# Attention of two streams: the order of the rows, of the turned maxima and of stream 1's last row

**Profiler page.** One profiled execution on the slowest core, in us unless ns is written; L12 is line 12 of the kernel. 1 busy time (PEld: TensorE's weight loads), 2 busy tenths in 40 slices (PEclk: granted clock), 3 DMA queues, 4 the chain that ended last, 5 costly groups with the idle time before them and its releaser, 6 DMA issues.

```text
span 1535.0 us, 25098 instructions
## 1 busy us (share of the span) xinstructions
PE 1332.5 (87%) x9968; PEld 945.0 (62%) x9968; DVE 1063.6 (69%) x2882; ACT 789.7 (51%) x1179; POOL 222.1 (14%) x228
## 2 busy tenths in 40 slices
PE   0899987899889998889979999788997999878995
PEld 0667765656557666666647667565655677656663
DVE  4777864478787776358877778447778778644676
ACT  3555653455455655355636645535555546534662
POOL 3001000042121010004321010003412010000003
PEclk9999999999989998899989999999998999979998
DMA  4000000000000000000000000000000000000000
GB/s 175 0 1 1 1 8 22 2 1 1 7 21 1 1 0 28 2 2 1 1 7 22 1 1 8 21 2 1 1 8 21 1 1 1 8 8 2 1 1 15
DMA packets 13681, 15.67 MB, mean 10 GB/s; under 512 B 2158, under 2 KB 10748, under 8 KB 13436
## 3 DMA queue, kind: packets, MB, share of 16 engines
q1 hardware_dynamic: 12508, 8.82, 1.9%
q10 hardware_dynamic: 1056, 5.24, 0.9%
HBM read 11.97 MB, written 2.10 MB: 9 GB/s over the span
## 4 chain that ended last, share of the span: by engine, by line
PE 47%; DVE 34%; ACT 11%; POOL 3%; issue 3%; DVEq 0%; POOLq 0%
PE ps L488 15%; PE ps L483 10%; DVE stats L1003 4%; ACT kf L913 4%; PE ps L493 4%; DVE xn L1023 4%; PE ps L494 4%; DVE sa L1105 2%; DVE sbb L1094 2%; PE ps L607 2%; ACT L834 2%; POOL rstd L432 2%; PE ps L478 2%; PE ps L596 2%; PE ps L611 2%
## 5 line engine op out<-in xcount | busy, mean ns | idle before, releaser
L432 POOL TENSOR_TENSOR rstd<-veps,HALF 128x4 f32<-128x4 f32 x96 | 105.2, 1096 | 1227.5 <-DVE veps L1015 1066.0
L499 PE MATMUL ps<-CONST 128*128 128x128 f32 x1552 | 191.9, 281 | 0.0
L499 PEld LDWEIGHTS ps<-CONST 128*128 128x128 f32 x1552 | 187.0, 198 | 1.7 <-issue 1.5
L797 ACT ACTIVATE hp<-ps,VECS 128x512 f32<-128x512 f32 x64 | 49.7, 777 | 262.7 <-PE ps L478 262.7
L488 PE MATMUL ps<-mr,WE 128*128 128x512 f32 x256 | 132.9, 601 | 2.7 <-ACT mr L937 2.7
L1055 DVE TENSOR_REDUCE smax<-ps 128x16 f32<-128x2048 f32 x32 | 73.3, 2291 | 86.1 <-PE ps L573 86.1
L483 PE MATMUL ps<-W,kf 128*128 128x128 f32 x1024 | 125.2, 275 | 0.0
L488 PE MATMUL ps<-mk,W 128*128 128x512 f32 x256 | 120.6, 616 | 4.6 <-DVE mk L1038 4.6
L483 PEld LDWEIGHTS ps<-W,kf 128*128 128x128 f32 x1024 | 119.5, 192 | 3.0 <-issue 3.0
L1276 DVE SCALAR_TENSOR_TENSOR x<-ps,gt,x 128x128 f32<-128x128 f32 x352 | 98.9, 343 | 16.1 <-PE ps L483 15.9
L493 PE MATMUL ps<-hp,W 128*128 128x512 f32 x192 | 106.4, 637 | 0.9 <-ACT hp L797 0.9
(11 more groups left out here) (172 smaller groups left out, 2622.6 us busy)
## 6 DMA issues: line engine op xcount, KB each, us to landing
W<-wl ACTq DMA_DIRECT2D x4, 832.0 KB, 5.5
x<-xs SPq DMA_DIRECT2D x8, 256.0 KB, 3.3
ctxs<-ctxT SPq DMA_DIRECT2D x8, 256.0 KB, 3.1
kf<-bias_rows SPq DMA_DIRECT2D x8, 256.0 KB, 2.6
out<-xn SPq DMA_DIRECT2D x8, 256.0 KB, 2.3
WE<-we ACTq DMA_DIRECT2D x1, 1536.0 KB, 9.1
ROWB<-rows SPq DMA_DIRECT2D x1, 268.0 KB, 5.4
kf<-wx ACTq DMA_DIRECT2D x1, 192.0 KB, 7.7
```

The lines of the kernel that those rows point to most:

```text
L432: nc.gpsimd.tensor_tensor(rstd[s][:, :], veps[s][:, :], HALF[:, :], ALU.pow).then_inc(sig["rstd"][s], 1)
L499: nc.tensor.matmul(ps[s][:, bank, 0:P], IDENT, IDENT, start=True, stop=True)
```

**Old kernel.**

- time, median of 3 runs: 1535.5 us (1534.83 to 1537.5)
- profiled execution: 1536.8 us, span 1535.0 us
- TensorE (PE) busy: 1332.5 us, 87%
- VectorE (DVE) busy: 1063.6 us, 69%
- ScalarE (ACT) busy: 789.7 us, 51%
- GpSimd (POOL) busy: 222.1 us, 14%
- mean granted TensorE clock: 0.961 of full speed
- chain that ended last: PE 47%, DVE 34%, ACT 11%, POOL 3%, issue 3%

**Computes.**

```python
q = proj(query, Wq, SQ)
k = proj(key, Wk, SKV)
v = proj(value, Wv, SKV)
scores = jnp.einsum('bhqd,bhkd->bhqk', q, k) / np.sqrt(HEAD_DIM)
scores = scores + attention_bias[:, None, None, :]
probs = jax.nn.softmax(scores, axis=-1)
out = jnp.einsum('bhqk,bhkd->bhqd', probs, v)
out = out.transpose(0, 2, 1, 3).reshape(B, SQ, EMBED)
return out @ Wo.T
```

**Patch.** Stream 0's first maximum is taken inside the last channel mix, and its spreading follows two products of that channel mix. Stream 0 then finishes its whole row 0 before stream 1's row 0 is scored; in the loop stream 0 works on row b while stream 1 works on row b - 1. A stream's maxima are turned one weighted product earlier than they are used. Stream 1's last row is computed between stream 0's first expert steps, and its output product comes in unit 1. The unread products after each turned maximum go from 3 to 1, those before the expert units from 8 to 4, and 6 new ones come after the first key scores. ScalarE's exponential table is asked for before stream 1's keys are kept. The amount of real work is the same.

```diff
--- before.py
+++ after.py
@@ -579,7 +579,7 @@
                         pe.wait_ge(sig["s_max"][s], past("s_max", p) + b + 1)
                         nc.tensor.transpose(ps[s][:, 0, 0:P], smax[s][:, :, :].rearrange("p g t -> p (g t)"),
                                             IDENT).then_inc(sig["mT"][s], 1)
-                        keep_turning(s, 3, 3)
+                        keep_turning(s, 3, 1)
 
                     def scores_by_key(s, b):
 
@@ -668,25 +668,6 @@
                         pe.wait_ge(sig["divided"][s], past("divided", p) + 1)
                         token_major(s, hT[s], WXO[:, :], 1).then_inc(sig["attn"][s], 1)
 
-                    keys_and_values(1)
-                    turn_maxima(0, 0)
-                    turned(1)
-                    for b in range(ROWS):
-                        scores_by_key(0, b)
-                        if b == 0:
-                            queries(1)
-                        scores_by_query(1, b)
-                        weighted(0, b)
-                        turn_maxima(1, b)
-                        scores_by_key(1, b)
-                        if b < ROWS - 1:
-                            scores_by_query(0, b + 1)
-                        else:
-                            heads_joined(0)
-                        weighted(1, b)
-                        if b < ROWS - 1:
-                            turn_maxima(0, b + 1)
-                    keep_turning(0, 3, 8)
 
 
                     if p == 0:
@@ -752,15 +733,43 @@
                                                     start=False, stop=True, skip_group_check=True)
                         last.then_inc(sig["z_done"][s], 1)
 
+                    keys_and_values(1)
+                    turn_maxima(0, 0)
+                    scores_by_key(0, 0)
+                    keep_turning(1, 0, 6)
+                    weighted(0, 0)
+                    turned(1)
+                    scores_by_query(0, 1)
+                    queries(1)
+                    scores_by_query(1, 0)
+                    turn_maxima(0, 1)
+                    for b in range(1, ROWS):
+                        scores_by_key(0, b)
+                        turn_maxima(1, b - 1)
+                        weighted(0, b)
+                        scores_by_key(1, b - 1)
+                        if b < ROWS - 1:
+                            scores_by_query(0, b + 1)
+                        else:
+                            heads_joined(0)
+                        weighted(1, b - 1)
+                        if b < ROWS - 1:
+                            turn_maxima(0, b + 1)
+                        scores_by_query(1, b)
+                    keep_turning(0, 3, 4)
+                    turn_maxima(1, ROWS - 1)
                     turned_tokens(0, 0)
+                    scores_by_key(1, ROWS - 1)
                     up(0)
                     router(0, 0)
-                    heads_joined(1)
+                    weighted(1, ROWS - 1)
                     for q in range(TURNS):
                         j, s, u = turn(q)
                         gate(q)
                         if q < TURNS - 1:
                             up(q + 1)
+                        if q == 1:
+                            heads_joined(1)
                         if q:
                             down(q - 1)
                         if u == 2:
@@ -899,11 +908,6 @@
                             nc.scalar.activation(sr[c][:, :], ps[c][:, 0, :], ACT.Sigmoid).then_inc(sig["sig"][c], 1)
 
 
-                    keys_kept(1)
-                    values_kept(1)
-                    tokens_kept(1)
-                    queries_kept(1)
-                    nc.scalar.preload_act_table_set("natural_log_exp_and_others")
                     def exponentials(s, b):
                         act.wait_ge(sig["st_ready"][s], past("st_ready", p) + b + 1)
                         act.wait_ge(sig["bias_loaded"][s], past("bias_loaded", p) + 32)
@@ -922,15 +926,24 @@
                         nc.scalar.activation(hT[s][:, toks], ps[s][:, 0, 0:P], ACT.Identity).then_inc(
                             sig["heads_out"][s], 1)
 
-                    for b in range(ROWS):
-                        for s in both:
-                            exponentials(s, b)
-                            heads_to_sbuf(s, b)
-                            if b == ROWS - 1:
-                                act.wait_ge(sig["heads_out"][s], past("heads_out", p) + ROWS)
-                                nc.scalar.activation(inv[s], inv[s], ACT.Exp, scale=-1.0).then_inc(
-                                    sig["inverse"][s], 1)
-
+                    def inverted(s):
+                        act.wait_ge(sig["heads_out"][s], past("heads_out", p) + ROWS)
+                        nc.scalar.activation(inv[s], inv[s], ACT.Exp, scale=-1.0).then_inc(sig["inverse"][s], 1)
+
+                    nc.scalar.preload_act_table_set("natural_log_exp_and_others")
+                    keys_kept(1)
+                    exponentials(0, 0)
+                    values_kept(1)
+                    heads_to_sbuf(0, 0)
+                    tokens_kept(1)
+                    queries_kept(1)
+                    for b in range(1, ROWS):
+                        exponentials(0, b)
+                        heads_to_sbuf(0, b)
+                        if b == ROWS - 1:
+                            inverted(0)
+                        exponentials(1, b - 1)
+                        heads_to_sbuf(1, b - 1)
 
                     def turned_out(s, j):
                         act.wait_ge(sig["xT"][s], past("xT", p) + 2 * LAYERS + 2 + j)
@@ -962,7 +975,10 @@
                         nc.scalar.activation(wT[s], ps[s][0:WROWS, 2, :], ACT.Identity).then_inc(sig["wT_out"][s], 1)
 
                     turned_out(0, 0)
+                    exponentials(1, ROWS - 1)
                     up_out(0)
+                    heads_to_sbuf(1, ROWS - 1)
+                    inverted(1)
                     for q in range(TURNS):
                         j, s, u = turn(q)
                         silu(q)
@@ -1175,28 +1191,21 @@
                         if time_mix:
                             rows_added(p, s, l)
                         if channel_mix:
+                            if not time_mix:
+                                maxima(0, 0)
                             dve.wait_ge(sig["sig"][c], past("sig", p) + m + 1)
                             dve.wait_ge(sig["cv"][c], past("cv", p) + m + 1)
                             need(c, done(c, nc.vector.tensor_tensor(sr[c][:, :], sr[c][:, :], ps[c][:, 1, :],
                                                                     ALU.mult)))
                             need(c, done(c, nc.vector.tensor_tensor(
                                 x[c][:, :, :], x[c][:, :, :], sr[c][:, :].rearrange("p (b t) -> p b t", t=P), ALU.add)))
+                            if not time_mix:
+                                maxima_to_blocks(0, 0)
                             if m == LAYERS - 1:
                                 need(c, done(c, nc.vector.tensor_tensor(x[c][:, :, :], x[c][:, :, :], x0[c][:, :, :],
                                                                         ALU.add)))
                             variances(c, x, EPS)
 
-
-                    maxima(0, 0)
-                    normed(1, xa, x).then_inc(sig["xn"][1], 1)
-                    maxima_to_blocks(0, 0)
-                    bias_parts(1)
-                    for b in range(ROWS):
-                        if b:
-                            maxima(0, b)
-                            maxima_to_blocks(0, b)
-                        maxima(1, b)
-                        maxima_to_blocks(1, b)
                     def heads_divided(s):
                         dve.wait_ge(sig["inverse"][s], past("inverse", p) + 1)
                         nc.vector.tensor_tensor(hT[s], hT[s], inv[s], ALU.mult).then_inc(sig["divided"][s], 1)
@@ -1296,12 +1305,24 @@
                         round_added(s, j)
                         variances(s, x, RMS_EPS, rms=True)
 
+                    bias_parts(1)
+                    normed(1, xa, x).then_inc(sig["xn"][1], 1)
+                    maxima(0, 1)
+                    maxima_to_blocks(0, 1)
+                    for b in range(1, ROWS):
+                        maxima(1, b - 1)
+                        maxima_to_blocks(1, b - 1)
+                        if b < ROWS - 1:
+                            maxima(0, b + 1)
+                            maxima_to_blocks(0, b + 1)
                     heads_divided(0)
                     heads_added(0)
                     normed(0, xa, x).then_inc(sig["xn"][0], 1)
-                    heads_divided(1)
+                    maxima(1, ROWS - 1)
+                    maxima_to_blocks(1, ROWS - 1)
                     compared(0, 0)
                     routed(0, 0)
+                    heads_divided(1)
                     for q in range(TURNS):
                         j, s, u = turn(q)
```

**Estimate beforehand.** TensorE in the attention and the chain it sits in were taken to set the pace. Entry, loop and ends net 5.4 us in each of four pairs, about 21 us in all, giving 1515 us, range 1502 to 1531.

**After the run.** Change in run time: -1.6%.

The changed kernel takes 1510.05 us, the median of six runs (1507.21 to 1515.15), for 1535.26 us before, now also of six: 25.2 us less. The ratio is 0.9838, 95% interval 0.9818 to 0.9859. The profiled execution took 1507.21 us, with a span of 1505.4 us (1535.0 before) and a mean granted clock of 0.976 (0.961 before); it is the fastest of the six, so the two traces lie somewhat further apart than the medians.

What follows compares the result with a forecast made beforehand.

Steps and rivals of the forecast that it cites:

- the term for the clock: Attention loop: with most fillers gone, the granted clock may fall for a third of the loop, giving about 1545 us.
- entry: Attention entry: first maximum moved into VectorE's idle time, so key scores start 5.6 us earlier in each of four pairs.
- loop: Attention loop: 12.75 us for 12.98 per cycle of two half-rows, only 0.5 us over two cycles; new idle time replaces fillers.
- end: Last attention stretch before the experts: stream 1's moved row lengthens it by about 6.0 us.
- Stream 1's row moved to the end: Ends of the attention: shortens the first stretch by about 5.3 us and lengthens the last by about 6.0 us.

**Why the prediction came out right, and where its sum was short.**

The kernel became 25.2 us faster, 1510.05 us for 1535.26; the forecast was 1515 us, 20.5 us less, with parts that add up to 21.6. The direction, and the reason for most of it, held; the term for the clock was missing.

**Main cause.** Before, TensorE stood idle for 4.27 us at the entry of each attention, until VectorE, busy with the channel mix's sums and variances, got to the first maximum; and it came out of that wait at half its clock. The change puts the maximum into time in which VectorE had nothing to do, and lets stream 0's row 0 run ahead without stream 1's tokens. It takes both: with the early maximum alone the kernel before took 1532.86 us (2.7 us less), and with everything but the early maximum the changed kernel took 1535.17 us (nothing gained by the median). In the traced execution of that last kernel the attention of the four pairs was 21.5 us longer than in the changed one, of 29.3 us that lie between before and after.

**How much is order and how much is clock.** With 14 products that nobody reads put into the old wait, and nothing else moved, the kernel before took 1527.13 us against 1537.32 beside it: 10.2 us, two fifths of the gain, without any reordering. In that kernel and in the changed one the second pair ran at the full clock (granted clock 1.00), so these two pairs, set side by side, show the order without the clock. From the first query scores to the first Silu they took 71.73 and 66.90 us: 4.8 us, or an estimated 19 us in four pairs, which with the 10 of the clock makes up the 29.3. By parts, in us gained in a pair:

| | forecast | first pair, before and after | full clock on both sides |
|---|---|---|---|
| entry: first query scores to stream 0's first key scores | 5.6 | 5.85 | 4.93 |
| on to the key scores of its second row | 5.3 | 5.44 | 4.38 |
| loop: on to the key scores of its last row | 0.5 | -0.17 | 1.32 |
| end: on to the first Silu | -6.0 | -5.78 | -5.80 |
| sum | 5.4 | 5.34 | 4.83 |

**The entry, forecast 5.6 us earlier in each pair: right.** The first key scores start 6.06 us behind the first query scores, for 11.91 before, 5.85 us less. Of these, 0.92 us are the clock's: with the wait filled, and the first maximum just as late, they start at 10.99.

**Stream 1's row moved to the end, forecast 5.3 us off the stretch behind the entry and 6.0 us onto the last: right in size.** In the first pair it was 5.44 and 5.78 us. With that row put back ahead of the experts the kernel took 1518.82 us, so its new place carries about 9 us of the 25. The shares of the single runs overlap and do not add up. Behind the entry a part comes from ScalarE, which the forecast did not name: before, it loaded its exponential table, 1.28 us, between the first key scores and their exponential, and after the change long ahead of them.

**The loop, forecast 12.75 us a cycle of two half-rows for 12.98: mis-sized.** It takes 12.47 us, and its two cycles with the entry into them were 1.32 us shorter at the full clock, where 0.5 was forecast; the stretch behind the entry gave 4.38 there for 5.3, so the two errors nearly cancel. In the first pair the clock took that back: the two cycles together took 26.15 us for 25.98.

**The clock, forecast only as a risk and put at nothing in the sum: the step that failed.** The forecast feared that with most of the unread products (the fillers) gone the clock would fall, to about 1545 us. Cutting the same fillers in the kernel before gave 1532.78 us, beside 1535.54, not slower, since a wait of 0.56 us stands in their place and the half-row stays at 6.49 us. What the forecast did not price is the clock that the long wait had cost before. The mean granted clock of the changed kernel was 0.969 to 0.976 in its six executions, for 0.961 in the traced one before, and filling the wait alone brought it from 0.961 to 0.964 up to 0.974 to 0.979. The pairs show it: two gained 5.3 and 5.4 us, and the two whose entry had run at 0.72 of the clock gained 10.0 and 8.6. The fear had a small true part: with one filler after each turned maximum three of four pairs have a slow stretch, and with three fillers none has; but the kernel with three took 1511.74 us, a ratio of 0.983 for 0.9838, so fillers and slow stretches cost about the same here.

The Trainium skill, "TensorE: Matmul & The Clock Gate", section "What's actually happening", tells that the array's clock is gated to half when the engine has been idle and is released by activity, in two states only. The traces agree: the same 32 products of the first key scores take 1.76 to 1.91 us behind the idle wait, in the four pairs of the kernel before, and 1.06 us where the wait is gone or filled with unread products.

**What stays open.** Why the kernel before lost more to the clock in its second and fourth pair than in its first and third, with the same work and the same wait, was not tried. It is no fixed property of these two: with the early maximum alone three of four pairs took over 76 us, in its traced execution. Nor was the loop's order run by itself, nor ScalarE's new order with its earlier table, nor the six new unread products.

**What to carry to other kernels.**

Look for the largest wait of the bounding engine at the seam between two stages, and for the engine that it waits for being idle just before: moving an operation across the seam pays only if the waiting engine's own order lets the next work through, so check what stands ahead of it in that queue. Price a wait of several microseconds on TensorE with the clock of what follows, and try the price by filling the wait with unread products. Here fillers that end in a wait cost nothing to keep, and gave nothing when cut (1532.78 us for 1535.54). And compare the stage that was changed, not the whole trace: the part outside the attention stretches, nearly all of it the same code, took from 1225.5 to 1244.0 us in the eight traces.

**What the runs showed of the hardware.**

One and the same wait, 4.27 us in the timeline of both, was followed in the first pair by a short slow stretch (clock 0.76 from 231 to 245 us) and in the second by a long one (0.72 over 31 us), worth 3.1 us more. The two entries do the same work. In the long one the granted clock was 0.50 in each window of 4 us from 610 to 626 us, though TensorE was busy for 2.79 to 4.00 us of each. So a clock loss read from one of several like stages is no measure of the others:

```profile
231.00:245.00 14.00, 9.73 (x82) 7.76 (x75) 9.25 (x22) 3.50 (x6) 1.01 (x1) 0.76 0.20 57
```
